# Attention and mixture-of-experts kernel: the stacks of q and k filled from on-chip tiles instead of from a DRAM scratch

## What was changed

The scratch in DRAM, its stores and the waits for them go. The host lays the columns of Wq and Wk (and their biases and factors) out by channel, head last, within each half of eight heads, so that one channel's eight heads lie on eight neighbouring partitions. A transfer from the 128 partitions of one on-chip tile (1 KB each) then fills 16 partitions of a stack with 8 KB each. Each half of a batch takes eight such transfers of 128 KB: high and low part, q and k, two places each. They wait for the evacuation (high) or the split (low) directly. Since the transfers now read `qk_hi` and `qk_lo`, the evacuation on ScalarE of the next batch waits for both halves of the stacks to have landed; before, it waited for the stores. `qk_hi` and `qk_lo` become four tiles each, and GpSimd's split two instructions for each of q and k instead of one.

```diff
-PART_ROWS = (0, 32)
+STACK_AT = (((0, 32), (16, 48)), ((0, 16), (32, 48)))
...
-        qk_hi = sb("qk_hi", [P, 2, KD, S], F32R)
-        qk_lo = sb("qk_lo", [P, 2, KD, S], F32R)
+        qk_hi = [[sb(f"qk_hi{i}{k}", [P, S], F32R) for k in range(KD)] for i in range(2)]
+        qk_lo = [[sb(f"qk_lo{i}{k}", [P, S], F32R) for k in range(KD)] for i in range(2)]
...
-                if n1:
-
-                    for half in range(KD):
-                        wait_apart(sp, stacked[n1.p][half], n1.pair * STACK_LOADS, s["sp_apart"])
-                    for i in range(2):
-                        sp.wait_ge(s["qk_split"], n1.done(2, i + 1))
-                        for j, part in enumerate((qk_hi, qk_lo)):
-                            for k in range(KD):
-                                sp.dma_start(qk_dram[n1.p, i, j, :, 8 * k:8 * k + 8].rearrange("d h c -> h d c"),
-                                             part[:, i, k].bitcast(F32)).then_inc(s["qk"[i] + "_stored"], 16)
                 for half in range(KD):
                     if n1:
 
                         ge(sp, s["scores2"], (n1.n - 1) * H - H // KD * (KD - 1 - half))
                         heads = slice(half * 8, (half + 1) * 8)
-                        q_parts = qk_dram[n1.p, 0, :, :, heads].rearrange("j d h c -> (j d) (h c)")
-                        if half == 0:
-                            sp.wait_ge(s["q_stored"], n1.done(64))
-                        for r0 in PART_ROWS:
-                            sp.dma_start(q_st[r0:r0 + 2 * DH, n1.p, heads].bitcast(F32), q_parts)\
-                                .then_inc(stacked[n1.p][half], 16)
-                        if half == 0:
-                            sp.wait_ge(s["k_stored"], n1.done(64))
-                        for j, r0 in enumerate(PART_ROWS):
-                            k_part = qk_dram[n1.p, 1, j, :, heads].rearrange("d h c -> d (h c)")
-                            sp.dma_start(k_st[r0:r0 + 2 * DH, n1.p, heads].bitcast(F32),
-                                         k_part.unsqueeze(0).broadcast_to([2, DH, 8 * S]))\
-                                .then_inc(stacked[n1.p][half], 16)
+                        for j, part in enumerate((qk_hi, qk_lo)):
+                            for i, stack in enumerate((q_st, k_st)):
+                                if half == 0 and j == 0:
+                                    sp.wait_ge(s["qk"[i] + "_evac"], n1.done())
+                                if half == 0 and j == 1:
+                                    sp.wait_ge(s["qk_split"], n1.done(2, i + 1))
+                                for r in STACK_AT[i][j]:
+                                    sp.dma_start(stack[r:r + DH, n1.p, heads].bitcast(F32),
+                                                 part[i][half][:].bitcast(F32))\
+                                        .then_inc(stacked[n1.p][half], 16)
...
-                        ge(act, s["qk"[j] + "_stored"], n1.n * 64)
+                        for half in range(KD):
+                            ge(act, stacked[1 - n1.p][half], (n1.pair + n1.p) * STACK_LOADS)
...
+    def by_channel(columns):
+        return columns.reshape(-1, KD, H // KD, DH).swapaxes(2, 3).reshape(-1, D)
```

More of the change, by code:

```diff
@@ L38 @@
 ROUND = 12582912.0
-PART_ROWS = (0, 32)
-STACK = 64
+STACK_AT = (((0, 32), (16, 48)), ((0, 16), (32, 48)))
 ROWS = P
@@ L109, in attention @@
 def attention(nc, x, cT, wmod, wqT, wkT, wvT, woT, bq, bk, bv, bo, spiral, helix, gate_w, h2_dram, x1_dram, modr_dram,
-              xs_dram, qk_dram, ident, padt, wk_all, base, run):
+              xs_dram, ident, padt, wk_all, base, run):
     ctx = ExitStack()
@@ L207, in attention @@
             ln_stats ln_aggr half_v seed rstd z_ready zT_ready h1_ready h1_lo_ready
-            q_ready k_ready q_evac k_evac qk_split q_stored k_stored v_ready v_evac
+            q_ready k_ready q_evac k_evac qk_split v_ready v_evac
             scores1 max_done nm_hi nm_lo nm_turned nmx_ready scores2 probs pv_done o_evac
@@ L222, in attention @@
         block = ctx.enter_context(nc.Block())
-        STACK_LOADS = 16 * 2 * len(PART_ROWS)
+        STACK_LOADS = 16 * 2 * 4
         @block.sync
@@ L370, in step @@
                         pool.wait_ge(s[name], n1.done())
-                        ge(pool, s["qk"[i] + "_stored"], n1.n * 64)
-                        g.tensor_tensor(qk_lo[:, i], qk[:, i], qk_hi[:, i].bitcast(F32), ALU.subtract)\
-                            .then_inc(s["qk_split"], 1)
+                        for k in range(KD):
+                            ins = g.tensor_tensor(qk_lo[i][k][:], qk[:, i, k], qk_hi[i][k][:].bitcast(F32), ALU.subtract)
+                        ins.then_inc(s["qk_split"], 1)
                     if n6:
@@ L439, in affine @@
                 for k in range(KD):
-                    ins = a.activation(out[:, k], bank[:, k], ACT.Identity, bias=shifts[:, k:k + 1],
+                    ins = a.activation(out[k], bank[:, k], ACT.Identity, bias=shifts[:, k:k + 1],
                                        scale=scales[:, k:k + 1])
@@ L459, in step @@
                         ge(act, s["h1_lo_ready"], n0.n)
-                        affine(h1, ps_m[1], cm1[:, n0.p, LN_SCALE1:], cm1[:, n0.p, LN_SHIFT1:])
+                        affine([h1[:, k] for k in range(KD)], ps_m[1], cm1[:, n0.p, LN_SCALE1:], cm1[:, n0.p, LN_SHIFT1:])
                     if n0 and i == 14:
                         ge(act, s["v_ready"], n0.n)
-                        affine(h1_hi, ps_m[1], cm1[:, n0.p, LN_SCALE1:], cm1[:, n0.p, LN_SHIFT1:])\
+                        affine([h1_hi[:, k] for k in range(KD)], ps_m[1], cm1[:, n0.p, LN_SCALE1:], cm1[:, n0.p, LN_SHIFT1:])\
                             .then_inc(s["h1_ready"], 1)
@@ L469, in step @@
                         ge(act, s["attT_ready"], n4.n)
-                        affine(att, ps_m[2], cm4[:, n4.p, GATE1:], cm4[:, n4.p, 12:]).then_inc(s["att_evac"], 1)
+                        affine([att[:, k] for k in range(KD)], ps_m[2], cm4[:, n4.p, GATE1:], cm4[:, n4.p, 12:]).then_inc(s["att_evac"], 1)
                     if n3 and i == 5:
@@ L477, in step @@
                         ge(act, s["qk_split"], n1.n * 2 - 1 + j)
-                        ge(act, s["qk"[j] + "_stored"], n1.n * 64)
+                        for half in range(KD):
+                            ge(act, stacked[1 - n1.p][half], (n1.pair + n1.p) * STACK_LOADS)
                         ge(act, s["bias_done"], 1)
-                        for out in (qk, qk_hi):
-                            ins = affine(out[:, j], ps_m[j], trig[:, j], bias_s[:, j])
+                        for out in ([qk[:, j, k] for k in range(KD)], [part[:] for part in qk_hi[j]]):
+                            ins = affine(out, ps_m[j], trig[:, j], bias_s[:, j])
                         ins.then_inc(s["qk"[j] + "_evac"], 1)
@@ L1489, in program @@
     yk_dram = nc.dram_tensor("yk_scratch", [TOK * TOPK, D], F32, kind="Internal").ap()
-    qk_dram = nc.dram_tensor("qk_scratch", [2, 2, 2, DH, H, S], F32, kind="Internal").ap()
     with ExitStack() as ctx:
@@ L1498, in program @@
         attention(nc, x, cT, wmod, wqT, wkT, wvT, woT, bq, bk, bv, bo, spiral, helix, gate_w, h2_dram, x1_dram,
-                  modr_dram, xs_dram, qk_dram, ident, padt, wk_all, base, run)
+                  modr_dram, xs_dram, ident, padt, wk_all, base, run)
         ffn(nc, wall, h2_dram, x1_dram, modr_dram, xs_dram, yk_dram, ident, padt, wk_all, base, run, out)
@@ L1510, in halves, with stacked @@
         return vector.reshape(KD, P).T
+    def by_channel(columns):
+        return columns.reshape(-1, KD, H // KD, DH).swapaxes(2, 3).reshape(-1, D)
+    def stacked(vector):
+        return halves(by_channel(vector))
     def columns(experts, shared):
@@ L1520 @@
     data = {
-        "x": a["attn_x"], "cT": a["c"].T, "wmod": a["wmod"], "wqT": a["attn_Wq"].T, "wkT": a["attn_Wk"].T,
-        "wvT": a["attn_Wv"].T, "woT": a["attn_Wo"].T, "bq": halves(a["attn_bq"]), "bk": halves(a["attn_bk"]),
-        "bv": a["attn_bv"], "bo": halves(a["attn_bo"]), "spiral": halves(np.repeat(a["attn_spiral_weight"], DH)),
-        "helix": halves(a["attn_helix_rotation"]),
+        "x": a["attn_x"], "cT": a["c"].T, "wmod": a["wmod"], "wqT": by_channel(a["attn_Wq"].T), "wkT": by_channel(a["attn_Wk"].T),
+        "wvT": a["attn_Wv"].T, "woT": a["attn_Wo"].T, "bq": stacked(a["attn_bq"]), "bk": stacked(a["attn_bk"]),
+        "bv": a["attn_bv"], "bo": halves(a["attn_bo"]), "spiral": stacked(np.repeat(a["attn_spiral_weight"], DH)),
+        "helix": stacked(a["attn_helix_rotation"]),
         "gate_w": a["ffn_gate_w"], "wall": wall,
```

## The computation

```python
q = (x @ Wq.T + bq).reshape(b, s, h, dh)
k = (x @ Wk.T + bk).reshape(b, s, h, dh)
v = (x @ Wv.T + bv).reshape(b, s, h, dh)
q = q * jnp.cos(rot)
k = k * jnp.sin(rot)
scores = jnp.einsum('bshd,bthd->bhst', q, k) / np.sqrt(dh).astype(np.float32)
scores = scores * spiral_weight[None, :, None, None]
attn = jax.nn.softmax(scores, axis=-1)
out = jnp.einsum('bhst,bthd->bshd', attn, v).reshape(b, s, d)
return out @ Wo.T + bo
```

## The kernel as it stood

| | |
|---|---|
| time, median of 3 runs | 1374.41 us (1371.57 to 1381.83) |
| the profiled execution: its own time, its span | 1376.96 us, 1375.0 us |
| TensorE busy | 954.9 us (69%) |
| VectorE busy | 890.7 us (65%) |
| GpSimd busy | 777.9 us (57%) |
| ScalarE busy | 568.2 us (41%) |
| DMA queue of SyncE (q1) | 108560 packets, 164.23 MB, 40.1% of 16 engines |
| DMA, whole program | 220.97 MB, mean 161 GB/s |

### One profiled run, no edit

The page is one execution under the profiler, slowest core; times in us unless marked ns, Lnnn a source line. Parts: engine busy times, 40 slices in busy tenths (PEclk is TensorE's granted clock), DMA queues, the critical chain, the costliest instruction groups (busy, mean ns, idle before and its releaser), DMA issues. The chain is left out here.

```text
span 1375.0 us, 26029 instructions
## 1 busy us (share of the span) xinstructions
PE 954.9 (69%) x7421; PEld 871.4 (63%) x7421; DVE 890.7 (65%) x2243; ACT 568.2 (41%) x1184; POOL 777.9 (57%) x1067
## 2 busy tenths in 40 slices
PE   3257887776778777786851018789999999856763
PEld 2256776666667666675741017788998999756663
DVE  7044576666667666676751207897887788649998
ACT  0234544444445444442410105666666666522220
POOL 5322235665676566667477105888888888822232
PEclk9768889999999889898965558999999999968775
DMA  3333444454555554545222685456665566358774
GB/s 105 78 101 107 114 121 151 143 155 144 163 164 149 154 158 147 155 152 172 89 98 102 240 296 181 141 157 179 184 183 171 179 177 179 93 196 281 257 264 150
DMA packets 134442, 220.97 MB, mean 161 GB/s; under 512 B 17859, under 2 KB 107181, under 8 KB 130224
## 3 DMA queue, kind: packets, MB, share of 16 engines
q1 hardware_dynamic: 108560, 164.23, 40.1%
q0 software_dynamic: 21408, 51.18, 10.3%
q10 hardware_dynamic: 4352, 4.20, 0.9%
HBM read 130.07 MB, written 97.57 MB: 166 GB/s over the span
## 5 line engine op out<-in xcount | busy, mean ns | idle before, releaser
L1400 PE MATMUL ps_gu<-x_hi,gu_s 128*96 128x256 f32 x1272 | 287.7, 311 | 56.8 <-DVE act L1381 48.2
L1167 POOL DMA_INDIRECT yk_scratch<-y_sb,ids x254 | 272.1, 1071 | 70.7 <-issue 55.0
L644 DVE TENSOR_REDUCE mx<-ps 128x2 f32<-128x512 f32 x256 | 175.5, 688 | 186.9 <-PE ps L871 183.8
L1400 PEld LDWEIGHTS ps_gu<-x_hi,gu_s 128*96 128x96 f32 x1272 | 205.2, 180 | 59.3 <-issue 43.7
L505 ACT ACTIVATE pt<-ps 128x512 f32<-128x512 f32 x256 | 152.4, 606 | 197.7 <-PE ps L885 193.8
L347 POOL DMA_INDIRECT xs_scratch<-rows,slot_u x192 | 191.5, 998 | 64.6 <-issue 61.4
L871 PE MATMUL ps<-k_st,q_st 128*128 128x256 f32 x512 | 123.9, 326 | 108.0 <-issue 69.3
L1400 PE MATMUL ps_gu<-x_lo,gu_s 128*96 128x256 f32 x636 | 191.5, 301 | 0.0
L871 PEld LDWEIGHTS ps<-k_st,q_st 128*128 128x128 f32 x512 | 85.3, 208 | 129.9 <-issue 110.5
L883 PE MATMUL ps<-q_st,k_st 128*128 128x256 f32 x512 | 144.9, 303 | 3.1 <-ACT pt L505 1.5
L885 PE MATMUL ps<-nmx,sel 128*128 128x256 f32 x512 | 139.5, 293 | 0.0
(11 more groups left out here) (199 smaller groups left out, 2274.5 us busy)
## 6 DMA issues: line engine op xcount, KB each, us to landing
xin<-xs_scratch SPq DMA_DIRECT2D x127, 264.0 KB
wres<-yk_scratch SPq DMA_DIRECT2D x16, 1536.0 KB, 6.8
q_st<-qk_scratch SPq DMA_DIRECT2D x64, 256.0 KB
k_st<-qk_scratch SPq DMA_DIRECT2D x64, 256.0 KB
xs_scratch<-padt SPq DMA_DIRECT2D x33, 264.0 KB, 2.6
qk_scratch<-qk_hi SPq DMA_DIRECT2D x64, 128.0 KB
qk_scratch<-qk_lo SPq DMA_DIRECT2D x64, 128.0 KB
wres<-in_wall SPq DMA_DIRECT2D x1, 5120.0 KB, 28.5
```

The lines of the kernel that those rows point to most:

```text
L644: v.tensor_reduce(mx[:, :, h], ps1[h % 2][:], axis=AX.X, op=ALU.max).then_inc(s["max_done"], 1)
L1167: g.indirect_dma_start(out=yk_dram, out_offset=bass.IndirectOffsetOnAxis(ap=ids[:, c % IB, i:i + 1], axis=0), in_=y_sb[:, c % YB, i], in_o ...
L1400: ins = t.matmul(out, a, b, start=start and i == 0, stop=stop and i == len(terms) - 1)
```

## Expected

Attention steps were taken as bound by the way of q and k into the stacks; at most 90 us of wait plus up to 35 of clock, a third given back, counted as 80: 1294 us, between 1245 and 1368.

## Timing with the edit

Run time went down by 6.8%.

| | before | changed |
|---|---|---|
| time, median (all runs) | 1375.41 us (1371.57 to 1381.83, 4 runs) | 1284.34 us (1278.03 to 1285.25, 4 runs) |
| ratio to before | | 0.9324, 95% interval 0.9285 to 0.9364 |
| profiled execution: time, span | 1376.96, 1375.0 us | 1278.03, 1276.1 us |
| first and last scores matmul of pass 1 (`scores1`) | 73.1, 676.9 us | 59.5, 577.0 us |
| `scores1` idle in TensorE waiting for a DMA | 21.2 us, 5 times, and most of "issue" 69.3 us, 11 times | none; "issue" 0.8 us, once |

A forecast was written before the change was run, and what follows sets the result against it.

The forecast's parts named there:

- the lag: Stack transfers: the same 15.5 us from issue to landing as the k loads, so the first eight are in by 442.
- The wait at TensorE: TensorE's wait for half 0 before a step's first scores goes: 4.9 us in a steady step, at most 90 us.
- Why the wait was there: Stores and their landing hold the last k load of half 0 back to 434.1-435.4 us; transfers can issue 9 us earlier.
- The clock: TensorE's granted clock, 0.50 after the idle time, costs some 2.5 us a step; up to 14 x 2.5 = 35 us more.
- The new wait on ScalarE: ScalarE's next evacuation of q waits for half 1, landing near 453 us, wanted about 449; gives back a third.
- The other side: Stack transfers: 1 KB pieces at half rate, half 1's lag 23 us, 14 steps 6.5 us longer, 1465 us; slower: 0.12.

## Looking back

### Why the prediction was right in time and wrong about the lag

**The main cause.** The kernel gained because TensorE's waits for slowly landing k loads went; ending the trip through DRAM adds nothing once these loads land fast. In the kernel before, each load of k into its stack read the same 16 rows of the scratch twice, in one transfer of the form [2, 16, 8 KB], and such a transfer ran on two of the 16 DMA engines (a DMA share of 0.13 while only these loads moved). With only these loads written as two transfers of [16, 8 KB] each, and all stores, waits and loads of the trip kept, the kernel took 1274.4 us, where it had taken 1376.5 in the same runs and the changed kernel takes 1284.3. The whole gain, and 10 us more, is in these loads' form. The change removed the form by accident, when it replaced the loads. What ending the trip alone, with transfers on two engines, would have given, no run shows.

The arithmetic fits: two such loads of 32 pieces of 8 KB fill half 0 (eight heads), so there are 64 pieces for half 0 and 128 for a batch. At 6 to 7 pieces a microsecond (2 engines, 310 ns each) half 0 alone keeps the two engines busy for 10 us and a batch for 20. Its loads were issued at 434.1 to 435.4 us and TensorE could go on at 450.9; the 5 us or so beyond the 10 fall where other transfers moved too (a DMA share of 0.96 from 438 to 442 us) and were not taken apart. Everything queued behind them waited too: an untouched load of x took 18.9 us from issue to landing, and takes 3.1 us with the k loads apart. The Trainium skill states the rule in DMA: Bandwidth & Descriptors, section "Why a DMA increments its semaphore by 16 and not by 1": a transfer is spread over the largest number of engines, up to 16, that divides the slowest dimension of both sides, which for a slowest dimension of 2 makes two, and on this kind of queue the lowest-numbered ones. The trace agrees (a share of 0.13 of 16 engines, 53 GB/s, while only these pieces move), and so does the run with the loads apart; which two engines they were, no run here shows.

**The wait at TensorE (predicted: at most 90 us would go).** Right. The 16 waits of 90.5 us before a step's first scores are 0.8 us after. A steady step went from 39.6 to 34.8 us, 4.8 us less, against the 4.9 us that TensorE had idled in it; the attention starts its first scores 13.6 us sooner and ends 99.9 us sooner.

**Why the wait was there (predicted: the stores and the wait for them hold the k loads back).** This is the step that failed. The stores did delay the loads, from about 421 to 434 us, but that delay costs a steady step nothing once the loads land fast: with the trip kept and the k loads spread, they leave at 361.5 us, land in 6.5 us and are in before TensorE wants them at 378.2. What made the delay hurt was the lag of 15.5 us from issue to landing, which the prediction read off the same rows and carried over to the new transfers as if it were the queue's. Most of it was two engines' backlog: the new transfers land in 4.0 to 6.4 us, and DRAM loads of the same bytes over all engines in 5.8 to 6.5 us. The backlog lengthened the delay as well: from the first store to the k loads of half 0 it is 15.8 us before (418.3 to 434.1) and 10.9 us with the k loads spread (350.6 to 361.5). The forecast that the wait at TensorE would go holds with either lag, by an estimate from the changed kernel's rows: issued by 355.6 us, half 0 would be in at 371.1 even with 15.5 us, and is wanted at 378.6. Traffic was not the cause either: with the 1 MB of stores per batch put back in the changed kernel, and nobody reading them, it took 1299.7 us, 15 us more and not 91.

**The clock (predicted: up to 35 us more).** Some 24 us of it came. Between its first and last scores of the attention TensorE was busy 460.8 us before and 436.7 us after, for the same 3737 matmuls, at a granted clock of 0.88 and 0.94. Not all of that shortens the attention: the waits that went from this stretch were 75.8 us (the 90.5 without the 14.7 ahead of the first scores), but TensorE's idle time fell by only 62.2 us (143.0 to 80.8), so 13.6 us of other idle time came in. After the change the granted clock still falls to 0.50 in most of the steady steps, as from 387 to 391 us, where TensorE had idled 3.7 us until 387.4 for VectorE's nmx.

**The new wait on ScalarE (predicted: gives back a third, 40 us).** The mechanism was right, place and size were not. It was forecast for every steady step, with half 1 landing at 453 us for a q evacuation wanted at 449. With landings of 6.4 us instead of 15.5, half 1, whose last issue ends at 370.2, is in by about 377, and the evacuation at 380.8 waits for the projection alone. It binds only three times, for the second to fourth batch, while the pipeline fills and the evacuations come 23 to 27 us apart (68.9, 92.3, 118.9 us): 18.7 us of idle time. With the tiles held twice the wait is gone and the kernel takes 1274.5 us instead of 1284.9: it cost 10.4 us. That is as much as the difference between the changed kernel and the one that only spreads the k loads: without the new wait, the kernel with the on-chip transfers and the kernel with the trip take the same time, 1274.5 and 1274.4 us.

**The other side (predicted: 1 KB pieces into 16 partitions at half the rate, 1465 us).** Such transfers are slow: 117 GB/s while half 1 moves (366 to 374 us of the changed kernel), against 226 GB/s while loads of 8 KB pieces, mainly of q into 32 partitions, run over all engines (368 to 370 us of the kernel with the k loads spread). But the k loads of before, on two engines, moved at 53 GB/s, so the lag fell instead of growing. The rate cost nothing in a steady step, since half 0 is issued by 355.6 us and wanted at 378.6.

**The sum.** 90 us of wait and up to 35 of clock less 40 of new wait gave 80; the runs show 102 us for the k loads spread, less 10 for the new wait, 91 measured. In the traces the last scores come 99.9 us earlier: 13.6 us because the first come sooner, 75.8 us of waits and 24.1 us of busy time, less 13.6 us of other idle time. The time, 1294 forecast and 1284 measured, came out near by luck: the new wait was put at 40 us and cost 10, the clock was counted in full where 24 of 35 us came, and the other idle time was not in the sum.

With only the k loads spread the last scores come 104.8 us earlier in the traces, and the parts are 7.6 us for the earlier start, 74.6 us of waits, 21.8 us of busy time and 0.8 us of other idle time. What stays open is what the 13.6 us of other idle time in the changed kernel are made of; the new wait on ScalarE is a candidate.

### What to carry to other kernels

When a wait ends with a DMA, look at that DMA's own lag before looking for the way to issue it earlier: here 15.5 us for 1 MB, and 15 to 19 us for untouched transfers behind it, with a DMA share of 0.13, said that a few engines were loaded and the others idle. A broadcast written as an outer dimension of 2 is such a case; write it as separate transfers, here with an outermost dimension of 16. And when a transfer begins to read a tile that was only stored before, hold the tile twice, or the engine that overwrites it may take over the wait (10.4 us here).

### What the runs showed of the hardware

In these windows the rate of the transfers went with the number of partitions that they write, and not with the size of their pieces. Windows of the kernel with the k loads apart (last two columns: DMA share, GB/s), first while mainly q loads into 32 partitions move, then while only k loads into 16 partitions do, both in pieces of 8 KB:

```profile
368.00:370.00 2.00, 2.00 (x25) 1.24 (x23) 1.97 (x6) 0.60 (x1) 1.05 (x6) 1.00 1.05 226
370.00:373.00 3.00, 1.86 (x17) 1.66 (x16) 3.00 (x8) 1.57 (x3) 2.90 (x5) 1.00 1.07 126
```

and of the changed kernel, with pieces of 1 KB into 16 partitions:

```profile
366.00:374.00 8.00, 6.64 (x58) 5.54 (x59) 7.83 (x25) 2.57 (x5) 5.33 (x16) 1.00 1.05 117
404.00:411.00 7.00, 5.86 (x56) 4.88 (x55) 6.29 (x16) 4.12 (x9) 5.14 (x11) 1.00 1.15 109
```

All engines are busy in each window, and those that write 16 partitions move about half as much (109 to 126 GB/s against 226): a piece of 8 KB took 310 ns alone and 870 to 1440 ns in the second window; a piece of 1 KB took 46 ns as a store to DRAM and 150 to 190 ns into the stacks. So a full DMA share can stand for half the bytes. The Trainium skill, SBUF — State Buffer, section "Door 1: The DMA port swizzle (why `[64,N]` ≈ `[32,N]`)", states that the rate goes by how many of the 16 ports the partitions of a transfer reach, which 16 neighbouring partitions do for a quarter of them and 32 for half; the two windows come near that ratio of 2, with 1.8. No run here varied the number of partitions alone.
